# Attention over heads: head sums kept apart and weighted at the end, value products and row work reordered

## The edit

GpSimd no longer keeps a running total: it writes the head sums of batches 0 to 5 into `part`, one slot each, and the differences and exponents of single steps are gone from GpSimd and ScalarE. VectorE puts the sum of batch 6 into the seventh slot, multiplies the seven slots by the factors in one instruction, and TensorE adds them to the sum of batch 7 with two identity products. Bias additions on VectorE start one batch earlier; value product 3 moves behind both head sums, and value product 5 between attended batches. At the start, GpSimd makes the four low parts of the query weights without a break, the values' low parts follow two head sums, and the row statistics, normalisations, row turns and projections 2 and 3 stand in another order. Six load semaphores of the two layers behind it are mapped to names used before (the map is left out below).

```diff
...
@@ -176,10 +177,8 @@
         maxima = k.sb(ctx, "a0_maxima", [P, 2, 3, P])
         runmax = k.sb(ctx, "a0_runmax", [P, NB, P])
         factor = k.sb(ctx, "a0_factor", [P, NB, P])
-        step = k.sb(ctx, "a0_step", [P, P])
         pairs = k.sb(ctx, "a0_pairs", [P, 2 * D])
-        part = k.sb(ctx, "a0_part", [P, 2, P])
-        total = k.sb(ctx, "a0_total", [P, P])
+        part = k.sb(ctx, "a0_part", [P, NB - 1, P])
         inv = k.sb(ctx, "a0_inv", [P, P])
         o = k.sb(ctx, "a0_o", [P, 2, C, P])
         whole = k.sb(ctx, "a0_whole", [P, 2, C, D])
...
@@ -242,13 +241,6 @@
         def _(pool):
             link = Link(pool, k.pool_own)
 
-            def difference(b):
-
-                pool.wait_ge(S["max_ready"], b + 1)
-                after_first(pool, S["step_exp"], b - 1)
-                nc.gpsimd.tensor_tensor(step[:, :], runmax[:, b - 1, :], runmax[:, b, :], ALU.subtract)\
-                  .then_inc(S["step_ready"], 1)
-
             def head_sum(b):
 
                 e = [exps(b, half).rearrange("p r c q -> p (r c q)") for half in range(2)]
@@ -256,42 +248,28 @@
                 link(nc.gpsimd.tensor_tensor(pairs[:, :], e[0], e[1], ALU.add))
                 link(nc.gpsimd.tensor_tensor(pairs[:, 0:D], pairs[:, 0:D], pairs[:, D:2 * D], ALU.add))
                 link(nc.gpsimd.tensor_tensor(pairs[:, 0:D // 2], pairs[:, 0:D // 2], pairs[:, D // 2:D], ALU.add))
-                out = part[:, 1, :] if b else total[:, :]
-                link(nc.gpsimd.tensor_tensor(out, pairs[:, 0:P], pairs[:, P:2 * P], ALU.add))
-
-            def running_total(b, more):
-
-                pool.wait_ge(S["step_exp"], b)
-                link(nc.gpsimd.tensor_tensor(total[:, :], total[:, :], step[:, :], ALU.mult))
-                nc.gpsimd.tensor_tensor(total[:, :], total[:, :], more, ALU.add).then_inc(S["total_ready"], 1)
-                pool.wait_ge(S["total_ready"], b)
+                nc.gpsimd.tensor_tensor(part[:, b, :], pairs[:, 0:P], pairs[:, P:2 * P], ALU.add)\
+                  .then_inc(S["part_ready"], 1)
+                pool.wait_ge(S["part_ready"], b + 1)
 
             link(nc.gpsimd.memset(k.mhalf[:, :], -0.5))
-            for b in range(NB):
+            for b in range(4):
                 k.row_rstd(pool, link, 0, b)
+            pool.wait_ge(S["w_high"], 1)
+            for c in range(C):
+                w_low(nc.gpsimd, S["wq_low"], wq_parts, 1, c)
+            for b in range(4, NB):
+                k.row_rstd(pool, link, 0, b)
+            for b in range(NB - 2):
+                head_sum(b)
                 if b == 1:
-                    pool.wait_ge(S["w_high"], 1)
-                for c in ({1: (0,), 2: (1,), 3: (2, 3)}.get(b, ())):
-                    w_low(nc.gpsimd, S["wq_low"], wq_parts, 1, c)
-            pool.wait_ge(S["w_high"], 2)
-            for c in range(C):
-                w_low(nc.gpsimd, S["wv_low"], wkv_parts, 0, c)
-            for b in range(NB - 2):
-                if b:
-                    difference(b)
-                head_sum(b)
-                if b:
-                    running_total(b, part[:, 1, :])
-            difference(NB - 2)
+                    pool.wait_ge(S["w_high"], 2)
+                    for c in range(C):
+                        w_low(nc.gpsimd, S["wv_low"], wkv_parts, 0, c)
             pool.wait_ge(S["max_ready"], NB)
             nc.gpsimd.tensor_tensor(factor[:, :, :], runmax[:, :, :],
                                     runmax[:, NB - 1, :].unsqueeze(1).to_broadcast([P, NB, P]), ALU.subtract)\
               .then_inc(S["spread_ready"], 1)
-            pool.wait_ge(S["part_ready"], 1)
-            running_total(NB - 2, part[:, 0, :])
-            difference(NB - 1)
-            pool.wait_ge(S["step_exp"], NB - 1)
-            nc.gpsimd.tensor_tensor(total[:, :], total[:, :], step[:, :], ALU.mult).then_inc(S["total_ready"], 1)
             for b in range(NB):
                 k.row_rstd(pool, link, 1, b)
             k.pool_count = link.n
@@ -345,8 +323,11 @@
                                                 e[:, r, :, :].rearrange("p c q -> p (c q)"),
                                                 start=half == 0 and r == 0, stop=half == 1 and r == 1 and more is None)
                 if more is not None:
-                    pe.wait_ge(S["total_ready"], NB - 1)
-                    last = nc.tensor.matmul(ps[:, KQ_BANK + b % 2, 0:P], k.ident[:, :], more[:, :], start=False, stop=True)
+                    pe.wait_ge(S["weighted"], 1)
+                    nc.tensor.matmul(ps[:, KQ_BANK + b % 2, :], k.ident[:, :],
+                                     more[:, 0:C, :].rearrange("p b q -> p (b q)"), start=False, stop=False)
+                    last = nc.tensor.matmul(ps[:, KQ_BANK + b % 2, 0:(NB - 1 - C) * P], k.ident[:, :],
+                                            more[:, C:NB - 1, :].rearrange("p b q -> p (b q)"), start=False, stop=True)
                 last.then_inc(S["sum_ready"], 1)
 
             def attend(b):
@@ -380,10 +361,11 @@
                         last.then_inc(S["kq_ready"], 1)
             k.arrived(pe, "a0_k")
             turn_rows(0)
-            for u in (2, 3):
-                project(u, wkv_parts, c_parts[:, :, :, 0:HALF], u)
-                turn_rows(u - 1)
+            turn_rows(1)
+            project(2, wkv_parts, c_parts[:, :, :, 0:HALF], 2)
+            turn_rows(2)
             turn_rows(3)
+            project(3, wkv_parts, c_parts[:, :, :, 0:HALF], 3)
             pe.wait_ge(S["wq_low"], C)
             pe.wait_ge(S["xt_low"], 4)
             for u in range(4, 8):
@@ -404,18 +386,17 @@
                 if 4 <= b < NB - 1:
                     values(b - 4)
             add_heads(SUM_ON_PE[0])
+            add_heads(SUM_ON_PE[1], more=part)
             values(3)
-            add_heads(SUM_ON_PE[1], more=total)
             values(4)
-            values(5)
             pe.wait_ge(S["shifted"], 2 * NB)
             for b in range(NB + 1):
                 if b < NB:
                     attend(b)
-                    if b < 2:
-                        values(6 + b)
                 if b >= 1:
                     turn_back(b - 1)
+                if 5 + b < NB:
+                    values(5 + b)
 
         @block.scalar
         def _(act):
@@ -427,10 +408,6 @@
             def w_high(i, parts_, slot):
                 k.arrived(act, f"a0_w{i}")
                 nc.scalar.copy(parts_[:, HI, :, :], whole[:, slot, :, :]).then_inc(S["w_high"], 1)
-
-            def step_exp(b):
-                act.wait_ge(S["step_ready"], b)
-                nc.scalar.activation(step[:, :], step[:, :], ACT.Exp, scale=scale).then_inc(S["step_exp"], 1)
 
             def copy_x(b):
                 act.wait_ge(k.xt_ready, b + 1)
@@ -452,12 +429,12 @@
             copy_kq(0, kT, 1, 0, 0)
             copy_kq(1, kT, 1, 1, 0)
             copy_x(0)
+            copy_x(1)
             w_high(1, wq_parts, 1)
             copy_kq(2, kT, 1, 2, 0)
-            copy_x(1)
-            copy_kq(3, kT, 1, 3, 0)
             copy_x(2)
             copy_x(3)
+            copy_kq(3, kT, 1, 3, 0)
             k.arrived(act, "ctxT1")
             nc.scalar.copy(c_parts[:, HI, :, HALF:TOK], k.ctxT[:, :, HALF:TOK]).then_inc(S["ctx_high"], 1)
             for u in range(4, 8):
@@ -475,11 +452,8 @@
                     act.wait_ge(S["shifted"], 2 * b + half + 1)
                     e = exps(b, half)
                     nc.scalar.activation(e, e, ACT.Exp, scale=scale).then_inc(S["exp_ready"], 1)
-                if b >= 2:
-                    step_exp(b - 1)
             act.wait_ge(S["spread_ready"], 1)
             nc.scalar.activation(factor[:, :, :], factor[:, :, :], ACT.Exp, scale=scale).then_inc(S["factor_ready"], 1)
-            step_exp(NB - 1)
             for b in range(NB):
                 copy_o(b)
 
@@ -525,7 +499,7 @@
                 b = SUM_ON_PE[n]
                 dve.wait_ge(S["sum_ready"], n + 1)
                 nc.vector.tensor_reduce(out, ps[:, KQ_BANK + b % 2, :].rearrange("p (c q) -> p q c", c=C),
-                                        AX.X, ALU.add).then_inc(S["part_ready"], 1)
+                                        AX.X, ALU.add).then_inc(S["part_late"], 1)
 
             def divide(b):
                 e = all_exps(b)
@@ -550,42 +524,54 @@
                 dve.wait_ge(S["pair_high"], 2 * n + 2)
                 low_part(nc.vector, c_parts[:, LO, pair, 0:HALF], k.ctxT[:, pair, 0:HALF], c_parts[:, HI, pair, 0:HALF])\
                   .then_inc(S["pair_low"], 1)
-            for b in range(NB):
+            def stats(b):
                 k.arrived(dve, f"x{b // 2}")
                 k.row_stats(dve, link, b)
-                if b >= 1:
-                    after_first(dve, k.xt_ready, b - 2)
-                    k.normed(dve, 0, b - 1, k.xn[:, (b - 1) % 2, :]).then_inc(k.xn_ready, 1)
-                if b >= 2:
-                    x_low(b - 2)
+
+            def normalise(b):
```

(44 more changed lines are left out.)

## The computation

```python
b, s, _ = q.shape                      # 8, 128, 512; head_num = 16
def proj(x, W, bias):
    y = x @ W.T + bias
    return y.reshape(b, s, head_num, hd).transpose(0, 2, 1, 3).reshape(b * head_num, s, hd)
Q = proj(q, Wq, bq)
K = proj(k, Wk, bk)
V = proj(v, Wv, bv)
scores = jnp.einsum('bqd,bkd->bqk', Q, K) / jnp.sqrt(jnp.asarray(hd, jnp.float32))
attn = jax.nn.softmax(scores, axis=0)
res = jnp.einsum('bqk,bkd->bqd', attn, V)
out = res.reshape(b, head_num, s, hd).transpose(0, 2, 3, 1).reshape(b, s, hd * head_num)
```

## The kernel as it stood

| Quantity | Value |
|---|---|
| Time, median of 3 | 1313.1 us |
| Profiled execution | 1313.76 us, span 1311.2 us |
| PE (TensorE) busy in the span | 1189.1 us, 91% |
| DVE (VectorE) busy | 894.4 us, 68% |
| ACT (ScalarE) busy | 420.3 us, 32% |
| POOL (GpSimd) busy | 495.8 us, 38% |
| First attention, the layer of the change | 0 to about 160 us |
| PE busy, granted clock, 70 to 80 us | 4.43 of 10 us, 0.94 |
| PE busy, granted clock, 80 to 90 us | 8.17 of 10 us, 0.55 |
| PE busy, granted clock, 100 to 110 us | 7.45 of 10 us, 0.70 |
| PE busy, granted clock, 110 to 120 us | 8.12 of 10 us, 1.00 |

### Profiler output for the unedited kernel

The page is one execution under the profiler, slowest core; times in us unless marked ns, Lnnn a source line. Parts: engine busy times, 40 slices in busy tenths (PEclk is TensorE's granted clock), DMA queues, the critical chain, the costliest instruction groups (busy, mean ns, idle before and its releaser), DMA issues. The chain is left out here.

```text
span 1311.2 us, 17438 instructions
## 1 busy us (share of the span) xinstructions
PE 1189.1 (91%) x5814; PEld 855.7 (65%) x5814; DVE 894.4 (68%) x1561; ACT 420.3 (32%) x1129; POOL 495.8 (38%) x476
## 2 busy tenths in 40 slices
PE   5978699899999999999999999867999989988986
PEld 4855464677777777777778777644788655544553
DVE  5556853877777767777767777644654669858996
ACT  4342121122322333223233233325332145511554
POOL 3085443644344343444444443212120203354552
PEclk9988889899999999999999999988999989989998
DMA  6000240110111101011110100014100030000001
GB/s 234 1 1 1 71 179 8 57 32 25 38 29 32 32 24 38 26 32 28 36 32 24 32 26 7 1 35 160 65 1 0 20 105 1 1 0 1 1 1 64
DMA packets 22713, 49.23 MB, mean 38 GB/s; under 512 B 4290, under 2 KB 5315, under 8 KB 21251
## 3 DMA queue, kind: packets, MB, share of 16 engines
q1 hardware_dynamic: 22658, 48.53, 11.3%
HBM read 46.42 MB, written 2.10 MB: 37 GB/s over the span
## 5 line engine op out<-in xcount | busy, mean ns | idle before, releaser
L911 POOL TENSOR_TENSOR a_qT<-a_turned 128x512 f32<-128x512 f32 x64 | 81.5, 1274 | 271.8 <-DVE a_turned L1131 271.8
L1070 ACT ACTIVATE a_prob<-ps,a_bias 128x128 f32<-128x128 f32 x256 | 90.6, 366 | 175.2 <-DVE a_bias L1160 175.2
L44 PE MATMUL ps<-a_xT,a_wq 128*128 128x512 f32 x288 | 126.3, 439 | 2.6 <-issue 2.6
L44 PE MATMUL ps<-a_wo,a_oT 128*128 (+1 forms) x256 | 112.7, 440 | 10.7 <-DVE a_oT L56 10.7
L1153 DVE COPY_PREDICATED ps<-a_hidden,a_fill 128x512 f32<-128x512 int32 x64 | 72.2, 1128 | 66.3 <-issue 65.7
L45 PE MATMUL ps<-a_xT,a_wq 128*128 128x512 f32 x288 | 115.3, 400 | 0.0
L46 PE MATMUL ps<-a_xT,a_wq 128*128 128x512 f32 x288 | 115.0, 399 | 0.0
L46 PE MATMUL ps<-a_wo,a_oT 128*128 (+1 forms) x256 | 102.2, 399 | 0.0
L127 POOL TENSOR_SCALAR varpe<-meanvar 128x1 f32<-128x1 f32 x64 | 30.5, 477 | 186.8 <-DVE meanvar L122 186.8
L45 PE MATMUL ps<-a_wo,a_oT 128*128 (+1 forms) x256 | 101.2, 395 | 0.0
L1011 PEld LDWEIGHTS ps<-a_kT,a_qT 128*128 128x128 f32 x512 | 66.1, 192 | 41.7 <-issue 38.8
(11 more groups left out here) (322 smaller groups left out, 2856.5 us busy)
## 6 DMA issues: line engine op xcount, KB each, us to landing
a_piece<-in_a_wq SPq DMA_DIRECT2D x32, 256.0 KB, 2.6
a_piece<-in_a_wo SPq DMA_DIRECT2D x32, 256.0 KB, 3.0
f_whole<-in_f_w SPq DMA_DIRECT2D x6, 1024.0 KB, 6.1
ctxT<-in_ctxT SPq DMA_DIRECT2D x3, 1024.0 KB, 7.5
x<-in_x SPq DMA_DIRECT2D x8, 256.0 KB, 8.4
f_w<-in_f_w SPq DMA_DIRECT2D x2, 1024.0 KB, 6.6
a_wk<-in_a_wk SPq DMA_DIRECT2D x8, 256.0 KB, 2.6
a_wv<-in_a_wv SPq DMA_DIRECT2D x1, 2048.0 KB, 11.8
```

The costliest lines, as they stand in the source:

```text
L44: nc.tensor.matmul(out, weights[HI], moving[HI], start=first, stop=False)
L911: nc.gpsimd.tensor_tensor(dst, turned[:, slot, 0, :], turned[:, slot, 1, :], ALU.add)\
L1070: nc.scalar.activation(prob[:, slot, h, :], ps[:, S_BANK, h * P:(h + 1) * P], ACT.Exp, bias=bias[:, slot, h:h + 1], scale=scale, accum_out ...
```

## On the chip

The kernel now needs 1.6% less time.

The changed kernel takes 1292.05 us, the median of four runs (1291.23 to 1293.75), beside 1313.3 us for the kernel before (1312.69 to 1319.38). The ratio is 0.9844 with a 95% interval of 0.9818 to 0.9870. The forecast was 1298.5 us, between 1294 and 1305.

A forecast was written before the change was run, and what follows sets the result against it. TensorE was taken to wait, after 74 us, on the in-order queues of ScalarE and VectorE. Minus 7, 5, 2.4 and 1 to 2 (clock), plus 1, summed to 15 less out of 1313.1: 1298.5 us, between 1294 and 1305.

The forecast's parts named there:

- The step that failed: After 74 us TensorE waits where ScalarE's and VectorE's queues are held up in order; three changes lie on that path.
- First: ScalarE's exponent ahead of two query copies waits for GpSimd, so TensorE waits 7.4 us; sums kept apart: minus about 7.
- The second step: Third value product waits 5.0 us for the first bias addition, ahead of the last scores; addition one batch earlier: minus about 5.
- The third step: Last shift to first division, 9.4 us in the old order, takes about 7 with the new chain: minus 2.4.
- the late value products: A third value product among the attended batches, with VectorE setting the end of the stage: plus about 1.
- The start: Early reordering brings little: fifth normalisation waits behind GpSimd's four low parts; queries still start near 29 us.
- give-back of the clock: TensorE ran at a lower granted clock after both waits, which should give back 1 to 2 us.
- The way to the other side: Early reordering and weighting, waiting for all seven sums, starve TensorE, lower its clock and eat the gain: 1316 us; slower 0.02.

## Looking back

### Why the forecast had the right sign and too small a size

**The main cause of the measured gain is that GpSimd's list of work, which sets a floor under the first division, became shorter and starts earlier.** The first division is VectorE's first multiplication of a batch by its factor over the total; it needs the work of all engines. Before, GpSimd waited 31.1 us for the value weights and then worked nearly without a gap from 69.7 to 118.1 us on head sums and a running total. TensorE took the total up at 120.63 us. So GpSimd was not the last there, but only 2.5 us behind TensorE: whatever relieves TensorE, VectorE and ScalarE alone can gain 2.5 us at this joint and no more. Counted from the maxima of the first batch, the last instruction of GpSimd's total started at 71.3 us before, and at the same 71.3 us in two kernels in which only the other engines were relieved. The change drops the running total, and it puts two of the six head sums into the idle time. With the head sums kept apart and nothing else changed, the kernel took 1305.05 us, 0.9944 of the time before. With the changed kernel's two early head sums put back behind the low parts of the value weights, it took 1302.02 us and not 1292.05, and the first division started at 113.88 us and not at 105.17, though the maxima of the last batch were as early as ever. That one placement carries 8.7 us up to the first division and about 10 us of the time; the separate sums carry about 7 to 8.

**The step that failed is the choice of the path, on which GpSimd did not stand.** The forecast said that of the changes three lie on the path, and worked all three along the waits of TensorE and VectorE. First, it read 7.4 us in which TensorE waited for two query copies, held behind an exponent on ScalarE that waited 8.57 us for GpSimd, and booked 7 us. The wait did go: the maxima of the fifth batch start 8.9 us earlier, 1.3 of it gained at the start. The Trainium skill, "PSUM — Partial Sum Buffer", section "Engine vs sequencer instructions", states that the queues of ScalarE, VectorE and GpSimd are strict first in, first out; the 8.57 us agree. But with that exponent moved behind the two copies, and GpSimd's work left as it was, the fifth batch's maxima also came 8.6 us earlier, the first division only 3.5, and the kernel took 1311.64 us, a ratio of 0.9994 (0.9974 to 1.0013): no gain that could be measured. Less the 1.1 us by which that trace started earlier, the 3.5 are 2.4, which matches the 2.5 us that GpSimd's list leaves. The exponent's place in the queue was not enough; the dependence on GpSimd was the limit.

**The second step, 5 us for the earlier bias addition, has the same fault.** Alone on the kernel before, that edit brought the maxima of the last batch 6.0 us earlier and the first division 2.4 us, because TensorE then waited 4.9 us for GpSimd's total; the time was 1313.67 us, ratio 1.0018. Together with the separate sums the last maxima came 14.1 us earlier, and the first division still only 6.8, because the factors waited for the sixth head sum. What the earlier bias addition is worth in the finished kernel was not measured by itself. The sum of the forecast treated its terms as independent. It came as near as it did by luck, because the whole change also moved two head sums into GpSimd's idle time, a part of the diff to which the forecast gave no term. With this part left out the same sum would have stood, and the kernel took 1302.02 us.

**The third step held.** The forecast had about 7 us from the last shift, the subtraction of the running maximum, to the first division. In the trace after, the last shift ends at 97.8 us and the division starts at 105.17, which is 7.4, so 2.0 us were saved where 2.4 were booked. Its premise, that nothing waits there for GpSimd, holds only with the two head sums early: with them late, VectorE idled 8.86 us before the weighting.

**The term that was furthest off is that of the late value products, which had the wrong sign.** It was booked as 1 us lost, for a third product among the attended batches, and the stretch from the first division to the layer's last statistics became 1.2 us shorter, 36.1 us and not 37.2. VectorE's idle time before the first residual addition went from 3.06 to 0.30 us, because the product that stood between the second attended batch and the turned rows of the first now comes behind those rows. Part of this went to one more bias addition of 0.6 us in this stretch and to two gaps of 0.4 us. With the old order of these products put back, the 3.06 us came back, and the layer ended 3.5 us later, 0.9 of it from the start of that trace.

**The other sizes.** The layer ended 19.1 us earlier (last statistics at 141.25, before at 160.34), where the forecast's terms make about 15. The start was booked at zero and gave 1.3 us in these two traces, about 1 us in the mean of all: the queries' first product started at 28.1 us, not near 29, since the fourth row's low part ran at 27.4. The waits of the first two steps gave 7.5 and 5.9 us and not 7 and 5, and the forecast's give-back of the clock, 1 to 2, fits the 1.1 us gained between the maxima of the fifth and the seventh batch. The late products are 2.2 us off, the waits together 1.4, the start 1.3. The last 1.7 us of the 20.8 by which the span shrank lie behind this layer. They are no larger than the scatter: behind the last statistics eight of the nine traces ran between 1147.7 and 1152.1 us more and the ninth 1157.1, in no order that follows the renamed load semaphores of the next two layers.

**The way to the other side did not open.** The forecast feared that starved stretches would lower TensorE's clock and eat the gain. In the trace after, the granted clock is 1.00 in every ten microseconds from 70 to 140 us, where it was 0.55 from 80 to 90 and 0.70 from 100 to 110 before. Where the head sums were put back late, it was 0.70 from 100 to 110 and 0.78 from 110 to 120, beside 2.57 busy microseconds of ten in the first of these stretches. Where only the bias additions were moved, it was 0.79 from 110 to 120 behind the 4.9 us wait, and 2.0 us of the 2.4 gained at the first division were lost again before the layer's end.

### What to carry to other kernels

A wait on a busy engine is worth its length only if no other list of instructions reaches the same joint later. Before booking it, follow every engine to that joint, above all the slow one whose rows show no idle time, note how many microseconds before the joint it is done, and ask when its list could have started. The worths of single edits did not add up here: the earlier bias additions brought 2.4 us at the joint by themselves and 0.4 us behind the separate sums, and what they bring in the finished kernel stays open. So a change of many parts is judged by taking single parts out of the finished kernel as well as by adding them to the old one.

### What the runs showed of the hardware

A normalisation on VectorE (128x512, float32) took 1.43 us and not 0.55 when it started 0.15 us into a GpSimd subtraction. The timeline of VectorE before, 21.5 to 26.5 us:

```profile
22.37 1.43 DVE L144 TENSOR_SCALAR xn<-x,meanvar,rstd 128x512 f32<-128x512 f32 x1 [2.59 <-POOL rstd L128]
```

The timeline of GpSimd over the same stretch:

```profile
22.22 1.30 POOL L56 TENSOR_TENSOR a_wq<-a_whole,a_wq 128x512 fp32r<-128x512 f32 x1
```

It ended 0.28 us after the GpSimd instruction did. The Trainium skill, "SBUF — State Buffer", section "SBUF: two separate sides", states that a VectorE instruction in a two-port mode, or with two inputs from SBUF while GpSimd reads SBUF, and a GpSimd instruction share a pair of ports under an exclusive lock: the one that starts first holds it for the whole instruction. This row agrees with such a lock, but no row shows which mode the normalisation ran in. In the changed order the normalisations stand clear of GpSimd's low parts and take 0.51 to 0.55 us each. A VectorE subtraction with one input in PSUM, which started at 21.41 us in the trace after, inside GpSimd's low parts (20.14 to 25.14), took its usual 0.69 us.

The same happens the other way round. The timeline of VectorE before, 137 to 140 us:

```profile
137.33 2.26 DVE L532 TENSOR_TENSOR ctxT<-ctxT,a_factor 128x2048 f32<-128x2048 f32 x1
```

The timeline of GpSimd over the same stretch:

```profile
137.50 2.17 POOL L127 TENSOR_SCALAR varpe<-meanvar 128x1 f32<-128x1 f32 x1 [19.42 <-DVE meanvar L122]
```

A GpSimd instruction on one element per partition, which took 0.22 us for each of the last three blocks of rows of the layer, took 2.17 us when it started 0.17 us into a division, and ended 0.08 us after it.
